# Prob times v two steps behind, projections reordered, and the last head pair folded by quarters

## What was changed

The projections come in another order, and x and the identity are loaded first. The first k tiles of both halves are made hi·hi first, before the low parts are there. The first pair's k tiles are stacked by chunk, the high parts apart from the low one, in twelve DMAs for six. The low part of wv and of one context chunk go to GpSimd; VectorE rounds two context chunks that ScalarE rounded. The last two v tiles are projected in attention's first two steps, into the bank that prob times v uses from step 2 on. Prob times v runs two steps behind the scores. The order of units in the steps changes. In the last pair the scores have a fourth bank and no longer wait for the first exponential of the step before. Pairs 0 to 3 are folded in its step 1, pairs 4 to 6 in its step 3; the last pair is folded alone, with its 256 columns as four quarters of 64 side by side on the partitions, so that its reciprocal is 64 wide. The half of the output projection for pairs 0 to 3 moves behind that fold.

```diff
-        HEAD = [("k", 0, 0), ("k", 1, 0), ("x",), ("v", 0), ("q",), ("k", 0, 1), ("k", 0, 2), ("k", 0, 3), ("v", 1),
-                ("k", 1, 1)]
-        REST = [("k", 1, 2), ("v", 2), ("k", 1, 3), ("v", 3), ("v", 4), ("v", 5), ("v", 6)]
-        JOBS = HEAD + REST
+        JOBS = [("x",), ("k", 0, 0), ("k", 1, 0), ("q",), ("k", 0, 1), ("v", 0), ("v", 1), ("k", 0, 2), ("k", 0, 3),
+                ("k", 1, 1), ("k", 1, 2), ("k", 1, 3), ("v", 2), ("v", 3), ("v", 4), ("v", 6), ("v", 5)]
         NJ = len(JOBS)
+        LATE_V = {0: ("v", 6), 1: ("v", 5)}
...
+            if job in LATE_V.values():
+                return pv_acc
...
-        ITEM_PLAN = ((1, 0), (1, 0), (1, 1), (0, 1), (1, 0), (1, 1), (1, 0))
-        FOLD_AT = 3
+
+        ITEM_PLAN = ((0, 1), (0, 1), (1, 0), (1, 1), (0, 1), (0, 1), (1, 1))
+        FOLD_AT = (1, 3)
+        QUARTER = S // GP
...
+        LAST_BANKS = [4 + (HG * (NG - 1) * STEPS + i) % 3 for i in range(3)]
+        LAST_BANKS.insert(1, 3)
 
         def score_bank(gs, h):
+            if gs >= (NG - 1) * STEPS:
+                return bank[LAST_BANKS[(HG * (gs - (NG - 1) * STEPS) + h) % 4]]
             return bank[4 + (HG * gs + h) % 3]
 
-        def slot_needs(item):
-            p = pos_of[item]
-            return p if p >= LAST_FOLD else p - 1
+        def exps_before(gs):
+
+            return HG * (gs - 1) if gs > (NG - 1) * STEPS else HG * gs - 1
...
-        LAG_V = 1
-        PV_AFTER = [[gs - LAG_V] if gs >= LAG_V else [] for gs in range(NG * STEPS)]
+        LAG_V = 2
+        LAG_LAST = 2
+        LAST_STEP = NG * STEPS - STEPS
+        PV_AFTER = [[] for gs in range(NG * STEPS)]
+        for done in range(NG * STEPS):
+            after = done + (LAG_LAST if done >= LAST_STEP else LAG_V)
+            if after < NG * STEPS:
+                PV_AFTER[after].append(done)
...
+                eng.dma_start(x_sb[:, :, :].rearrange("p i d -> p (i d)"), x).then_inc(S_("x_in"), 16)
+                eng.dma_start(ident[:, :], ident_in).then_inc(S_("ident_in"), 16)
                 load_chunk(0)
                 load_w("k", wk)
-                eng.dma_start(x_sb[:, :, :].rearrange("p i d -> p (i d)"), x).then_inc(S_("x_in"), 16)
                 load_w("q", wq)
                 eng.dma_start(cols_c[:, :], cols).then_inc(S_("cols_in"), 16)
-                eng.dma_start(ident[:, :], ident_in).then_inc(S_("ident_in"), 16)
+                load_chunk(1)
                 load_w("v", wv)
-                load_chunk(1)
                 load_chunk(2)
...
+                def first_k(c, parts):
+                    for j in parts:
+                        eng.dma_start(k_st[j:128:SLOTS, 0, chunk(c)].bitcast(fp32),
+                                      kp[KPARTS[j]][0:128:GP, 0, chunk(c)].bitcast(fp32))\
+                           .then_inc(S_(f"k_in0_{c}"), 16)
+
+                def first_k_hi(c):
+                    eng.wait_ge(S_("proj_read"), job_at["k", 0, c] + 1)
+                    first_k(c, [j for j in range(NB) if KPARTS[j] == 0])
+
+                def first_k_lo(c):
+                    wait_low(eng, ("k", 0, c))
+                    first_k(c, [j for j in range(NB) if KPARTS[j] == 1])
+
+                eng.wait_ge(S_("rows_set"), 2)
+                first_k_hi(0)
+                first_k_lo(0)
                 wait_low(eng, ("q",))
                 stack_q(eng, 0)
-                wait_low(eng, ("k", 0, NCH // 2 - 1))
-                stack_k(eng, 0, 0, NCH // 2, "k_in_first")
-                wait_low(eng, ("k", 0, NCH - 1))
-                stack_k(eng, 0, NCH // 2, NCH, "k_in0")
+                for c in range(1, NCH):
+                    first_k_hi(c)
+                    first_k_lo(c)
...
-                for c in C_SIDE:
-                    ctx_lo(eng, c)
+                weight_lo("v")
+                ctx_lo(eng, 3)
...
+                        if gs in LATE_V:
+                            evacuate(LATE_V[gs])
...
+                def divide_last(g):
+                    item = ("last", g)
+                    w = HG * DK
+                    rows = slice(w * (g % GK), w * (g % GK) + w)
+                    eng.wait_ge(S_("sums_made"), KT + 1)
+                    sums, values = sums_and_values(item, QUARTER)
+                    eng.reciprocal(rec[:, 0:QUARTER], sums).then_inc(S_("rec_made"), 1)
+                    eng.wait_ge(S_("rec_made"), KT + 1)
+                    eng.wait_ge(S_("slot_made"), pos_of[item] + 1)
+                    for n in range(GP):
+                        of = slice(w * n, w * n + w)
+                        eng.tensor_tensor(divided[rows, QUARTER * n:QUARTER * n + QUARTER],
+                                          values[of, :], rec[of, 0:QUARTER], ALU.mult)\
+                           .then_inc(S_("o_divided"), 1)
+                    eng.wait_ge(S_("o_divided"), KT + GP)
+                    parts_of_attn(KT - 1, rows)
+                    eng.wait_ge(S_("attn_hi"), KT + 1)
+                    low_of_attn(KT - 1, rows)
...
+                def fold_last(g):
+                    item = ("last", g)
+                    sums, values = sums_and_values(item, QUARTER)
+                    eng.wait_ge(S_("slot_read"), LAST_FOLD)
+                    eng.wait_ge(S_("o_copied"), g + 1)
+                    for dst, fold, done in ((sums, fold_sum, S_("sums_made")), (values, fold_v, S_("slot_made"))):
+                        for n in range(GP):
+                            w = HG * DK
+                            last = eng.matmul(dst[w * n:w * n + w, :],
+                                              fold[:, :, :].rearrange("p h c -> p (h c)"),
+                                              o_sb[:, g % NO, QUARTER * n:QUARTER * n + QUARTER],
+                                              start=True, stop=True, skip_group_check=True)
                         last.then_inc(done, 1)
...
+                def first_keys():
+                    for a, b in ((0, 0), (0, 1), (1, 0)):
+                        if a:
+                            eng.wait_ge(S_("wk_split"), 1)
+                        elif b:
+                            eng.wait_ge(S_("c_lo0"), 1)
+                        else:
+                            eng.wait_ge(S_("c_hi0"), 1)
+                            eng.wait_ge(S_("wk_hi"), 1)
+                        for m in range(KT):
+                            for k in range(KT):
+                                last = eng.matmul(ring_bank(("k", m, 0))[:, 0:width(0)],
+                                                  (w_hi, w_lo)[a]["k"][:, k, 128 * m:128 * m + 128],
+                                                  (cT_hi, cT_lo)[b][:, k, chunk(0)], start=(k == 0 and not a and not b),
+                                                  stop=(k == KT - 1 and a == 1), skip_group_check=True)
+                            if a:
+                                last.then_inc(S_("proj_made"), 1)
+
+                project(("x",))
+                stay_warm(WARM_KEYS, bank[0], warm_bf[:, :])
+                first_keys()
+                project(("q",))
+                project(("k", 0, 1))
+                project(("v", 0))
+                project(("v", 1))
+                project(("k", 0, 2))
+                unit_at(0, 0)
+                unit_at(0, 1)
+                project(("k", 0, 3))
+                unit_at(0, 2)
+                project(("k", 1, 1))
+                unit_at(0, 3)
+                project(("k", 1, 2))
+                project(("k", 1, 3))
+                unit_at(0, 4)
+                unit_at(0, 5)
+                project(("v", 2))
+                unit_at(0, 6)
+                project(("v", 3))
+                unit_at(0, 7)
+                unit_at(1, 0)
+                project(("v", 4))
+                unit_at(1, 1)
+                turn_max(0)
+                unit_at(1, 2)
+                unit_at(1, 3)
...
                     scores(gs)
+                    if gs in LATE_V:
+                        project(LATE_V[gs])
+                    if gs == max(LATE_V) + 1:
+                        eng.wait_ge(S_("proj_read"), NJ)
                     for item in ITEMS[g][step][0]:
                         MAKE[item[0]](*item[1:])
                     for done in PV_AFTER[gs]:
                         weigh_v(done)
                     for item in ITEMS[g][step][1]:
                         MAKE[item[0]](*item[1:])
-                eng.wait_ge(S_("slot_read"), LAST_FOLD)
                 eng.wait_ge(S_("wo_split"), 1)
-                for k in range(KT - 1):
-                    out_project(k)
                 for gs in range(sum(PV_AFTER, [])[-1] + 1, NG * STEPS):
                     weigh_v(gs)
                 warm_rows = wo_hi[:, 0, :]
                 stay_warm(WARM_COPY, bank[3], warm_rows)
-                fold_output(KT - 1)
+                fold_last(NG - 1)
+                for k in range(KT - 1):
+                    out_project(k)
                 stay_warm(WARM_TURN, bank[3], warm_rows)
```

(128 more changed lines are left out.)

41 lines of the change are left out of this document (22 added, 19 removed).

## The computation

```python
a = layernorm(x)                                   # no scale or shift
q, k, v = a @ wq + bq, ctx @ wk + bk, ctx @ wv + bv  # 16 heads of 16
scores = einsum('bhsk,bhtk->bhst', q, k) / 4       # 512 x 1601 for each head
attn = softmax(scores) @ v                         # exact row maximum is subtracted
x = x + tanh(g_xattn) * (attn @ wo + bo)
y = layernorm(x)
gates = entmax(y @ Wr + br)                        # 8 experts
h = relu(einsum('td,edf->etf', y, W1) + b1)        # f = 1024
x = x + tanh(g_ffn) * einsum('etd,te->td', einsum('etf,efd->etd', h, W2) + b2, gates)
```

## The kernel as it stood

| | |
|---|---|
| median of 3 runs | 220.02 us (219.83 to 220.45) |
| the profiled execution: time, and span of its slowest core | 219.81 us, 217.9 us |
| busy: TensorE / VectorE / ScalarE / GpSimd | 95% / 75% / 69% / 17% |
| granted TensorE clock from 20 to 30 us | 0.83 |
| granted TensorE clock in every other stretch asked for | 1.00 |
| first scores of attention (L1032) in the chain | 39.00 us |
| first expert matmul (L1110) in the chain | 121.47 us |

### Profiler output for the unedited kernel

One profiled execution on the slowest core, in us unless ns is written; L12 is line 12 of the kernel. 1 busy time (PEld: TensorE's weight loads), 2 busy tenths in 40 slices (PEclk: granted clock), 3 DMA queues, 4 the chain that ended last, 5 costly groups with the idle time before them and its releaser, 6 DMA issues.

```text
span 217.9 us, 4842 instructions; the slowest of 8 cores (215.8 to 217.9 us)
## 1 busy us (share of the span) xinstructions
PE 207.2 (95%) x1872; PEld 163.3 (75%) x1872; DVE 162.8 (75%) x320; ACT 151.2 (69%) x312; POOL 37.4 (17%) x55
## 2 busy tenths in 40 slices
PE   8789699899999999999998999999999999999994
PEld 8679478445444544443468999999999999999994
DVE  1666597989889898890537498798699787878552
ACT  3395133789898898988720688888688888888540
POOL 9369720000000522505001000500000000000000
PEclk9999799999999999999999999999999999999999
DMA  6952573649910003200400015545555555000001
GB/s 152 271 169 91 226 279 149 264 147 262 347 65 3 0 0 111 86 3 9 186 0 3 0 21 200 192 174 191 192 192 174 217 192 188 9 3 0 0 3 48
DMA packets 6791, 26.27 MB, mean 121 GB/s; under 512 B 1288, under 2 KB 2832, under 8 KB 4720
## 3 DMA queue, kind: packets, MB, share of 16 engines
q1 hardware_dynamic: 6768, 25.96, 34.3%
HBM read 19.98 MB, written 0.26 MB: 93 GB/s over the span
## 4 chain that ended last, share of the span: by engine, by line
PE 85%; DMA 4%; ACT 4%; DVE 3%; SPq 2%; issue 1%; DVEq 0%
PE psum L1110 21%; PE psum L1128 21%; PE psum L1045 13%; PE psum L1032 9%; PE psum L979 8%; PE psum L921 7%; DMA wv_raw<-in_wv 3%; ACT prob L568 2%; PE psum L914 2%; PE psum L994 1%; DMA k_st<-kp_lo 1%; PE psum L1057 1%; DVE mx L679 1%; DVE rec L708 1%; PE psum L1007 1%
## 5 line engine op out<-in xcount | busy, mean ns | idle before, releaser
L679 DVE TENSOR_REDUCE mx<-psum 128x2 f32<-128x800 f32 (+2 forms) x64 | 60.8, 989 | 8.2 <-PE psum L979 7.9
L568 ACT ACTIVATE prob<-psum 128x512 f32<-128x512 f32 (+1 forms) x112 | 57.3, 565 | 9.1 <-PE psum L1032 6.3
L749 DVE TENSOR_TENSOR w_lo<-w_raw,w_hi 128x512 fp32r<-128x512 f32 x56 | 38.4, 686 | 12.2 <-ACT w_hi L552 12.1
L552 ACT ACTIVATE w_hi<-w_raw 128x512 fp32r<-128x512 f32 x64 | 40.2, 629 | 0.0
L1128 PE MATMUL psum<-w_hi,h_hi 128*128 128x256 f32 x128 | 36.1, 282 | 0.0
L1128 PE MATMUL psum<-w_lo,h_hi 128*128 128x256 f32 x128 | 35.9, 281 | 0.0
L1128 PE MATMUL psum<-w_hi,h_lo 128*128 128x256 f32 x128 | 35.9, 281 | 0.0
L1045 PE MATMUL psum<-prob,v_sb 128*17 128x256 f32 (+1 forms) x416 | 35.0, 385 | 0.4 <-ACT o_sb L558 0.3
L1110 PE MATMUL psum<-xT_hi,w_hi 128*128 128x256 f32 x128 | 33.3, 282 | 0.0
L599 ACT ACTIVATE r_sb<-psum,cols_c 128x256 f32<-128x256 f32 x64 | 30.2, 472 | 4.4 <-PE psum L1110 3.1
L1110 PE MATMUL psum<-xT_hi,w_lo 128*128 128x256 f32 x128 | 33.0, 280 | 0.0
(11 more groups left out here) (144 smaller groups left out, 266.8 us busy)
## 6 DMA issues: line engine op xcount, KB each, us to landing
w_raw<-in_W SPq DMA_DIRECT2D x16, 1024.0 KB, 6.1
k_st<-kp_hi SPq DMA_DIRECT2D x14, 200.2 KB, 2.3
k_st<-kp_lo SPq DMA_DIRECT2D x7, 200.2 KB, 2.3
ctx_raw<-in_ctxT SPq DMA_DIRECT2D x2, 400.0 KB, 8.2
q_st<-qp_hi SPq DMA_DIRECT2D x4, 128.0 KB, 2.1
ctx_raw<-in_ctxT SPq DMA_DIRECT2D x1, 402.0 KB, 3.1
ctx_raw<-in_ctxT SPq DMA_DIRECT2D x1, 399.0 KB, 9.6
wk_raw<-in_wk SPq DMA_DIRECT2D x1, 256.0 KB, 5.2
```

The lines of the kernel that those rows point to most:

```text
L552: eng.activation(dst, raw, ACT.Copy).then_inc(S_("we_hi"), 1)
L568: eng.activation(prob[gs % PR][0:r, 0:len(tiles), h, :], score_bank(gs, h)[0:r, 0:S * len(tiles)] .rearrange("p (n s) -> p n s", s=S), ACT ...
L679: eng.tensor_reduce(mx2[:, g % 2, st, :, c], slot_of(item).rearrange("p (h t) -> p h t", h=HG)[:, :, 0:real_width(c)], AX.X, ALU.max).then ...
L749: eng.tensor_tensor(dst, raw, hi.bitcast(fp32), ALU.subtract).then_inc(S_("we_lo"), 1)
```

## Forecast, written ahead of the run

VectorE's maxima were taken to set the head, waits on exponentials the middle, with the experts unchanged on a gapless TensorE. Gains 2.5 + 1.5 + 2.4 = 6.4 us, less mutual losses, gave 214.0 us, range 210.5 to 217.5.

## Timing with the edit

New time over old: 0.9755, so faster.

The kernel took 214.3 us (median of 214.15, 214.29 and 215.23) where the one before took 219.93: a ratio of 0.9755, with a 95% interval of 0.973 to 0.978, which is 5.4 us less (4.8 to 5.9). A fourth execution took 230.29 us, with two cores at a granted clock of 0.87, and it and others like it are left out throughout.

The account below looks back on a forecast made before the run.

Parts of the forecast that it names:

- the tail: From the last pair's scores to the experts: narrower reciprocal, output projection off the path, fourth bank; 2.4 us gained.
- the head: Stretch up to attention's start: first unit 4.5 us earlier, less what is given back; net 2.5 us gained.
- the lag: Attention's middle: prob times v two steps behind avoids waiting for a just-ended exponential; 0.2 us a group, 1.5 us.
- 0.5 us is given back: Between first unit and attention: one more low part between the maxima costs about 0.5 us.
- the doubled stacking DMAs: Slower case: on one queue, with x loaded early, they hold first unit at 23.5 us; attention stretches; 221.5 us; slower 0.08.
- four small products: Fold of the last pair: four products in place of one give back 0.1 us.
- the output projection's 0.91 us: Ahead of the last prob times v: it leaves the path, and about half counts as gain.
- The fourth bank: Last pair: its scores can run ahead of the exponentials; about 0.8 us gained.
- the middle: Attention's eight groups from 39.00 to 110.17 us: a wait removed by the lag, 1.5 us over seven groups.

## Afterwards

### Why the prediction was right, and where its terms were off

Forecast were 214.0 us, within 210.5 to 217.5, and measured 214.3. The main cause is the one forecast: attention starts earlier, by 3.11 us on cores at full clock, before the first pair gives 1.26 back. The second is the tail, which with the last pair gave 2.0. Stacking the first pair's k by halves again, in the changed kernel, put attention's start 2.9 us back and the time at 217.84 us. But one reason given was wrong (VectorE as what sets the head's pace), one gain didn't come (the lag's), and part of the agreement of the time is luck.

- **The first unit (the first of the matmul groups whose row maxima VectorE takes) starts about 4.5 us earlier, at 19 us.** It came at 19.00 on a core at full clock and at 20.63 on the slowest. The gain was 3.7 and 2.85 us. The place was right; the start it was reckoned from, 23.48 us, belonged to a late core. The slowest core of after is the one whose clock fell, at 10.8 us, behind a wait of 2.0 us for the rounding of wk.
- **VectorE sets the stretch from there to attention, so attention moves with the unit; 0.5 us is given back.** Attention moved 3.11 of the 3.70 us, 0.6 given back, so the size was right. The reason was wrong: twelve maxima of 0.95 us fill much of the stretch, but they are a small part of the chain. In before's chain from 23.48 to 39.00 us VectorE stands with 1.90 us and TensorE with 13.1. On a core at full clock VectorE stands with 3.8 of 14.5 us, and TensorE was busy for 14.1 of them, VectorE for 12.4. With the last two v tiles put back into that stretch of the changed kernel it grew from 15.07 to 17.18 us; had VectorE set the pace, TensorE would have had room for them.
- **The new order of jobs brings the gain, and the doubled stacking DMAs are a risk.** Neither part of the head gives it alone. The new order with k stacked by halves gave attention 0.1 us, since the third chunk waited for the fourth behind three maxima; chunks with the old order gave 0.75; both gave 3.1. The smaller DMAs were the condition for the gain. They cost the queue 0.59 us each, and one of 50 KB landed in 1.9 us by the median, where one of 100 KB in the kernel with halves took 1.9 to 2.0. The Trainium skill, "DMA: Bandwidth & Descriptors", section "Anatomy of one DMA — SWDGE (gpsimd) path", has a DMA's time as some 2.0 us fixed and the rest by its bytes, for DMAs that GpSimd issues. The 1.9 us here, for DMAs that SyncE issues, is near that: half the bytes hardly shortened them.
- **The two late v tiles cost 1.5 us.** They cost 1.56: the first pair took 9.05 us with them and 7.49 without. Projected ahead of attention they cost 2.1, so putting them late was right. It had a second use that the forecast didn't name. Two steps behind, prob times v leaves TensorE partly idle in attention's first steps, and with nothing else put there the clock fell in them: on three of eight profiled cores of the kernel before with chunks and the lag, and on one with the v tiles put back.
- **The lag takes a wait away, 0.2 us a pair, 1.5 in all.** This step failed. With the lag and stacking by chunk alone, six pairs took 53.45 us for 53.41. The 0.46 us that after gained came with the rest of the change, most likely the new places of the units, which were not tried alone. Nothing followed from VectorE and ScalarE being 8% idle: the same row of before has TensorE busy 10.00 of 10.00 us, so the profile shows no idle time of TensorE there for the lag to remove.
- **The tail gives 2.4 us.** It gave 0.17 in the last pair's scores and 1.84 behind them. The reciprocal took 0.57 us for 1.77, as forecast. What was mis-sized most are the four small products: they give back not 0.1 but 0.55 to 0.58 us (1.0 for 0.44), as each takes 0.22 us, with 0.03 between them. The fold's own matmuls returned 0.26 of it. So the fold by quarters gave 0.91, measured against the same kernel with the last pair folded at full width. The other 0.93 came from what else changed there, the output projection's 0.91 us that left the path above all, of which half was forecast. The fourth bank gave 0.60 for the 0.8 forecast. Without it the last pair took 9.39 us, longer than before's 8.85; it now also holds the fold of pairs 4 to 6 (0.98 us of matmuls), and no run shows whether that is the reason.
- **The clock wasn't in the sum.** Behind 1.8 us of idle TensorE, the kernel before lost half its clock for about 3 us, on some cores in each of the 23 executions timed beside the experiments; the profile's 0.83 from 20 to 30 us showed it. After starts its units with no such wait, and the clock fell on 1 of 24 cores, in the projections. Filling the idle alone, in the kernel before, gave 0.4 us.

The stage gains at full clock add to 4.3 us, and the clock's 0.4 makes 4.7, with 5.4 measured (4.8 to 5.9). The rest is not settled; it is as large as the shifts of the kernel before between three sets of executions (219.93, 219.71 and 219.39 us).

The sum forecast was 6.4 us, cut by hand to 6: 2.5 from the head, 1.5 from the middle, 2.4 from the tail. Measured were 1.85 (3.11 less 1.26), 0.46 and 2.0, together 4.3. So the time was nearer than the terms, and that much is luck: all three parts gave less than forecast, the middle 1 us less, and the clock and the unsettled rest, both left out, filled the gap.

### What to carry to other kernels

When work is moved forward, look at the size of the pieces in which its inputs are handed over: an earlier consumer gains little while one DMA bundles its chunk with a later one, whose producer it has itself put back. Which engine sets a stretch is read from the chain and from trying more work in it, not from one engine's total. Compare stages on cores at the same granted clock, and fill an idle stretch of TensorE if a dense stretch follows it; work that has to be done anyway can fill it, as the late v tiles did here. Cut a wide slow operation into partitions only if the small ones that must put it together again cost less than it saves: here four products took 1.0 us for one of 0.44, and the reciprocal saved 1.2.

### What the runs showed of the hardware

- The clock fell on some cores and not on others with the same idle stretch: in the kernel before on 29 of 80 cores in one set of executions and on 39 of 104 in another. With the stretch filled by 30 small matmuls it fell on none of 56.
- A fall to 0.50 for about 3 us made the stretch from the first unit to attention 15.5 to 15.7 us long instead of 14.5.
- VectorE's reciprocal from PSUM took 1.77 us for 256 columns on 128 partitions, the same on 32, and 0.57 for 64 columns on 128.
- A product of 32 partitions by 64 columns took 0.22 us, half of the 0.44 for 256 columns on 32 partitions or on 128.
